# Cross-attention and channel-mix FFN on eight cores: projections and mixed channels in plain fp32, with weight sums on TensorE, 128-row products, packed keys and new orders

## The chip, the cores and the metric

One Trainium2 chip, all eight NeuronCores. Each core computes 4 of the 32 batches with its own copy of the weights; the cores exchange nothing. The metric is device time in microseconds of the slowest core.

## The reference

For each batch of 256 tokens x (256 channels), 77 keys y and a key mask:

```
z  = layernorm(x)
xp = relu(z W^T + b);  yp = relu(y W^T + b)
x1 = x + softmax(xp yp^T, masked) y
z  = layernorm(x1);  zp = z shifted by one token (zero first)
r  = sigmoid((mu_r z + (1 - mu_r) zp) W_r^T)
k  = (mu_k z + (1 - mu_k) zp) W_k^T
out = x1 + r * (relu(k)^2 W_v^T)
```

Everything is float32.

## The kernel before

A core's work is four batches (b = 0 to 3) of two token tiles (t = 0, 1) of 128; channels are two chunks (c, e) of 128. Each engine has one list of calls written out by hand, and semaphores tie them together. No planner is involved: an instruction waits its turn on its engine, then for its semaphores.

SyncE (L172 to L196) issues all large loads first, one queue: w of the first projection (XP), xT0, x0, w_nat (a second copy of that weight), yT, xT1, x1, xT2, x2, y, xT3, x3, WK, WR, WV. Then the outputs. POOL issues two small loads, columns (biases and mixing factors) and mask.

A *split* product is three products: the operand is cut into a high part (type fp32r, a cast) and a low part (a subtraction), and parts3 (L697) adds hi*hi, hi*lo, lo*hi. A *plain* product is one fp32 instruction, which the trace records as two passes. Casts are made by ScalarE and VectorE (inputs_high, weight_high, mix_high, keys_high, square_high), low parts by POOL and VectorE (inputs_low, weight_low, mix_low, value_low, keys_low). Before, the projections of x (project_x, kinds HH, LH, HL, after a zeroing product) and y (project_y), the r channel (channel_r) and the value product (channel_kv) are split; the k channel (channel_k) is plain for batches 0, 2, 3 (PLAIN_K, L25).

The first layernorm isn't applied to x. The raw x is projected, and add_mean_bias (L733) adds std*b - mean*rowsum(W) by a product of 6 rows: ms_rows (mean and std in parts, transposed by transpose_ms, written by rows_ms) and wb_rows (weight sums by ScalarE's weight_sums from w_nat, and bias; transpose_wb, rows_wb). relu_u makes xp; relu_yp makes yp. The scores are left multiplied by std, and the exponentials divide by it. Each score tile first gets a one-row product with the mask (L765), then four fp32 passes (L767). VectorE takes the greatest value (greatest, scale_greatest), ScalarE the exponentials, TensorE transposes them (transpose_prob), copy_probT moves them, attend multiplies by y, residual1 gives x1. Then stats2, moments2, add_eps2, POOL's spread2 (1/std), norm2, transpose_z, scale_z and add_before (token shift), the channels, relu_k, square_k, value product, tanh_r, gate, residual2, output.

The first ten products (L858, WARM) multiply zeros. TensorE's list stands at L860 to L912, ScalarE's at L397 on, VectorE's at L603 on, POOL's at L271 on. Eight PSUM banks are shared in turn; a wait on an earlier reader stands ahead of each reuse.

## Time and profile before

| | us |
|---|---|
| median of 3 runs | 63.14 (62.64 to 64.08) |
| the profiled execution | 62.36 |
| its span, slowest core (3) | 60.7 |
| spans of the eight cores | 58.2 to 60.7 |
| TensorE products busy | 49.6 (82%) |
| VectorE busy | 42.0 (69%) |
| POOL busy | 30.7 (51%) |
| ScalarE busy | 30.2 (50%) |
| read from HBM | 4.04 MB |

The span goes from the first to the last instruction of a core; the execution's own time is 1.66 us longer. Times within a view are counted from the span's start. Engines: PE is TensorE's products, PEld its weight loads, DVE is VectorE, ACT is ScalarE, POOL is GpSimd, SPq is SyncE's DMA queue. Groups overlap, so busy times don't add up to the span.

### The profile page before, as it was taken

The page shows a single profiled execution, that of the slowest core. Times are in us where ns is not written, and L with a number is a line of the kernel's source. Part 1 is how long each engine was busy: PE and PEld are TensorE (multiplying, and loading weights), DVE is VectorE, ACT ScalarE, POOL GpSimd, SP SyncE. Part 2 cuts the span into 40 slices and gives each one's busy share as a digit, 9 for nine tenths or more (in the row PEclk, how much of TensorE's full clock was granted, in tenths as well). Part 3 has the DMA queues.
Part 4 walks back from the last instruction along what each step waited for, and adds up shares of the span by engine and source line. Part 5 has one row for each costly group of instructions (what it writes and reads, how often), then busy time and mean ns, then how long its engine had stood idle before and what let it go on. Part 6 is the DMA issues. An engine that isn't in the chain of part 4 may idle for free.

```text
span 60.7 us, 1302 instructions; the slowest of 8 cores (58.2 to 60.7 us)
## 1 busy us (share of the span) xinstructions
PE 49.6 (82%) x304; PEld 40.9 (67%) x304; DVE 42.0 (69%) x121; ACT 30.2 (50%) x76; POOL 30.7 (51%) x51
## 2 busy tenths in 40 slices
...
GB/s 0 174 244 68 200 302 336 352 273 273 271 155 16 16 0 5 0 0 0 5 0 0 0 0 0 11 0 5 0 0 0 0 0 0 0 39 144 166 185 167
DMA packets 2895, 5.17 MB, mean 85 GB/s; under 512 B 379, under 2 KB 635, under 8 KB 2888
## 3 DMA queue, kind: packets, MB, share of 16 engines
...
q8 instruction: 3, 0.05, 0.4%
...
HBM read 4.04 MB, written 1.05 MB: 84 GB/s over the span
## 4 chain that ended last, share of the span: by engine, by line
PE 57%; DMA 12%; DVE 8%; issue 8%; ACT 3%; SPq 3%; DVEq 2%; POOL 2%; ACTq 0%; POOLq 0%
DMA yT<-y_feat 12%; PE bank L814 9%; PE bank L730 7%; PE bank L767 6%; PE bank L700 5%; PE bank L747 5%; PE bank L702 5%; PE bank L701 5%; PE bank L783 4%; PE bank L737 3%; DVE xn L545 2%; PE bank L775 2%; DVE exp_bias L513 2%; PE bank L797 2%; POOL rstd L243 2%
## 5 line engine op out<-in xcount | busy, mean ns | idle before, releaser
L259 POOL TENSOR_TENSOR mix_r_lo<-mix_r,mix_r_hi 128x512 fp32r<-128x512 f32 x3 | 3.8, 1271 | 8.1 <-DVE mix_r_hi L560 4.2
L474 DVE BATCH_NORM_STATS2 bn<-x 128x6 f32<-128x256 f32 x8 | 3.0, 418 | 5.7 <-DMA x<-x_tok 5.6
L814 PE MATMUL bank<-mix_k,w 128*128 128x256 f32 x24 | 5.6, 382 | 0.0
L767 PE MATMUL bank<-yp,xp 128*128 128x77 f32 x32 | 5.4, 290 | 0.0
L858 PE MATMUL bank<-zeros 128*128 128x512 bf16 x10 | 3.8, 560 | 1.7 <-POOL zeros L200 1.7
L214 POOL TENSOR_TENSOR xT_lo<-xT,xT_hi 128x512 fp32r<-128x512 f32 x3 | 3.8, 1273 | 2.3 <-DVE ve L485 2.3
L814 PEld LDWEIGHTS bank<-mix_k,w 128*128 128x128 f32 x24 | 4.4, 190 | 0.7 <-issue 0.2
L269 POOL TENSOR_TENSOR w_lo<-w,w_hi 128x512 fp32r<-128x512 f32 x3 | 4.2, 1402 | 1.3 <-DVE w_hi L460 1.3
L225 POOL TENSOR_TENSOR mv<-ve,half 128x2 f32<-128x2 f32 x4 | 2.8, 697 | 4.0 <-DVE ve L485 4.0
L265 POOL TENSOR_TENSOR k_lo<-k_act,k_hi 128x512 fp32r<-128x512 f32 x3 | 3.9, 1288 | 1.9 <-DVE k_act L569 1.9
L700 PE MATMUL bank<-w_hi,mix_r_hi 128*128 128x256 f32 x16 | 4.8, 297 | 0.0
L700 PE MATMUL bank<-w_hi,k_hi 128*128 128x256 f32 x16 | 4.7, 294 | 0.0
L371 ACT ACTIVATE mix_k<-bank,cols 128x256 f32<-128x256 f32 x8 | 3.4, 480 | 2.6 <-PE bank L797 2.6
L243 POOL TENSOR_TENSOR rstd<-ve,neg_half 128x2 f32<-128x2 f32 x4 | 3.1, 782 | 2.8 <-DVE ve L540 2.8
L701 PE MATMUL bank<-w_lo,k_hi 128*128 128x256 f32 x16 | 4.5, 281 | 0.0
L702 PE MATMUL bank<-w_hi,k_lo 128*128 128x256 f32 x16 | 4.5, 280 | 0.0
L702 PE MATMUL bank<-w_hi,mix_r_lo 128*128 128x256 f32 x16 | 4.5, 280 | 0.0
L701 PE MATMUL bank<-w_lo,mix_r_hi 128*128 128x256 f32 x16 | 4.5, 279 | 0.0
L767 PEld LDWEIGHTS bank<-yp,xp 128*128 128x128 f32 x32 | 4.2, 190 | 0.4
L338 ACT ACTIVATE xp<-bank 128x512 f32<-128x512 f32 x4 | 2.4, 593 | 4.0 <-PE bank L737 4.0
L545 DVE TENSOR_SCALAR xn<-x,mv,rstd 128x256 f32<-128x256 f32 x6 | 3.9, 675 | 0.7 <-POOL rstd L243 0.7
L783 PE MATMUL bank<-y,probT 77*128 77x256 f32 x16 | 4.1, 378 | 0.0
...
## 6 DMA issues: line engine op xcount, KB each, us to landing
...
```

What stands on the lines that cost most here:

```text
L214: pool.tensor_tensor(xT_lo[:, b], xT[:, b], xT_hi[:, b].bitcast(F32), ALU.subtract).then_inc(xT_lo_ready[b], 1)
L243: pool.tensor_tensor(rstd2[:, q], ve2[:, q], neg_half[:, q], ALU.pow).then_inc(rstd2_ready, 1)
L265: pool.tensor_tensor(k_lo[:, b], k_act[:, b], k_hi[:, b].bitcast(F32), ALU.subtract).then_inc(k_lo_ready[b], 1)
L269: pool.tensor_tensor(w_lo[:, m], w[:, m], w_hi[:, m].bitcast(F32), ALU.subtract).then_inc(w_lo_ready[m], 1)
L545: dve.tensor_scalar(xn2[:, g, :], x1[:, g, :], mv2[:, g, 0:1], rstd2[:, g:g + 1], ALU.subtract, ALU.mult).then_inc(xn2_ready[g], 1)
L700: pe.matmul(o, st_hi(c), mv_hi(c), start=(c == 0), stop=False)
L701: pe.matmul(o, st_hi(c), mv_lo(c), start=False, stop=False)
L702: i = pe.matmul(o, st_lo(c), mv_hi(c), start=False, stop=(c == chunks - 1))
L730: pe.matmul(u_bank[b][:, e * L:(e + 1) * L], kind[0][:, XP, c, e * P:(e + 1) * P], kind[1][:, b, c], start=False, stop=False)
L767: i = pe.matmul(o, xp[:, c, b * L + t * P:b * L + (t + 1) * P], yp[:, c, b * K:(b + 1) * K], start=False, stop=(c == C - 1))
L783: i = pe.matmul(by_tile(attn_bank[b])[:, t, :], probT[:, TB * b + t, :], y[:, b, :], start=True, stop=True)
L814: i = pe.matmul(o, w[:, WK, c, q], mix[K_][:, b, c], start=(c == 0), stop=(c == C - 1))
```

## The change

It does these things:
- Projections of x and y, and the k and r channels for all batches, are plain; their high and low parts go. Only the value product stays split. Its weight's high part moves from VectorE to ScalarE.
- Weight sums come from a product of the weight with a tile of -1 (sum_weights); the copy w_rows isn't loaded.
- Tiles of 6, 77 or 96 rows are padded with zeros to 128: mean-and-bias product, transposes, attention.
- Keys, columns and mask are one load (keys_in). The mask is written for two batches at a time by open_scores, one product of 308 columns; for batches 2 and 3 the mean-and-bias product comes first in project_x.
- Some evictions move from ScalarE to VectorE (rows_wb, relu_u(1), copy_probT(0) and (2)), rows_ms(2) and square_k(2) move to ScalarE; shift2 moves to VectorE; POOL takes square_k(3) and last sums one tile at a time.
- Loads and all engines' lists have new orders.

The diff, cut to its core, with common indentation taken off:

```diff
+KEYS = YT + COLS + MASK
+PLAIN_X, PLAIN_K, PLAIN_R = (0, 1, 2, 3), (0, 1, 2, 3), (0, 1, 2, 3)
+MEAN_LAST = (0, 1)
...
+y = sb("y", [P, NB, D])
...
+wb_parts = sb("wb_parts", [P, C, P])
+wb_rows = sb("wb_rows", [P, D], F32R)
+ms_parts = sb("ms_parts", [P, T, P])
+ms_rows = sb("ms_rows", [P, NB, L], F32R)
...
+sp.dma_start(keys[:, :], keys_in).then_inc(yT_loaded, 16)
+sp.dma_start(x[:, tiles(1)], x_tok[1]).then_inc(x_loaded[1], 16)
 sp.dma_start(xT[:, 0], x_feat[0]).then_inc(xT_loaded[0], 16)
-sp.dma_start(x[:, tiles(0)], x_tok[0]).then_inc(x_loaded[0], 16)
-sp.dma_start(w_nat[:, :, :], w_rows).then_inc(w_nat_loaded, 16)
-sp.dma_start(yT[:, :, :], y_feat).then_inc(yT_loaded, 16)
+sp.dma_start(x[:, tiles(2)], x_tok[2]).then_inc(x_loaded[2], 16)
+sp.dma_start(x[:, tiles(3)], x_tok[3]).then_inc(x_loaded[3], 16)
 sp.dma_start(xT[:, 1], x_feat[1]).then_inc(xT_loaded[1], 16)
-sp.dma_start(x[:, tiles(1)], x_tok[1]).then_inc(x_loaded[1], 16)
+sp.dma_start(w[:, WK], w_in[WK]).then_inc(w_loaded[WK], 16)
+sp.dma_start(xT[:, 3], x_feat[3]).then_inc(xT_loaded[3], 16)
+sp.dma_start(w[:, WV], w_in[WV]).then_inc(w_loaded[WV], 16)
+sp.wait_ge(y_pad_ready, 1)
+sp.dma_start(y[0:K], y_tok).then_inc(y_loaded, 16)
 sp.dma_start(xT[:, 2], x_feat[2]).then_inc(xT_loaded[2], 16)
...
 sp.dma_start(w[:, WR], w_in[WR]).then_inc(w_loaded[WR], 16)
-sp.dma_start(w[:, WV], w_in[WV]).then_inc(w_loaded[WV], 16)
...
+    for g in range(TB * b, TB * b + TB):
+        sp.wait_ge(out_ready[g], 1)
     sp.dma_start(out[b], gated[:, tiles(b)]).then_inc(stored, 16)
...
 pool.memset(zeros[:, :], 0.0).then_inc(zeros_ready, 1)
-pool.dma_start(cols[:, :, :], columns).then_inc(cols_loaded, 16)
-pool.dma_start(mask_u8[:, :], mask).then_inc(mask_loaded, 16)
+pool.memset(minus_one[:, :], -1.0).then_inc(minus_one_ready, 1)
+pool.memset(fill_zeros[:, :], 0.0).then_inc(fill_ready, 1)
...
+pool.memset(prob[:, :, K:], 0.0).then_inc(prob_pad_ready, 1)
...
+def square_k(b):
+    pool.wait_ge(relu_ready, b + 1)
...
+def residual2(b, t):
+    g = TB * b + t
+    pool.wait_ge(gated_ready, g + 1)
+    pool.tensor_tensor(gated[:, g, :], th[:, g, :], x1[:, g, :], ALU.add).then_inc(out_ready[g], 1)
...
-    pool.tensor_tensor(w_lo[:, m], w[:, m], w_hi[:, m].bitcast(F32), ALU.subtract).then_inc(w_lo_ready[m], 1)
-weight_low(XP)
-inputs_low(0)
 std1_of(0)
+parts_ms(0)
 low_wb()
-parts_ms(0)
-inputs_low(1)
 std1_of(1)
 parts_ms(1)
-inputs_low(3)
 std1_of(2)
+std1_of(3)
 parts_ms(2)
-std1_of(3)
 parts_ms(3)
-weight_low(WK)
-weight_low(WR)
 spread2(0)
-shift2_of(0)
 spread2(1)
-mix_low(0, R_)
-mix_low(1, K_)
-mix_low(1, R_)
 spread2(2)
-shift2_of(2)
 value_low(0)
 spread2(3)
+residual2(0, 0)
 value_low(1)
-mix_low(2, R_)
-value_low(2)
-residual2(2)
+residual2(0, 1)
+square_k(3)
+residual2(1, 0)
+residual2(1, 1)
+residual2(2, 1)
+residual2(3, 0)
...
-        act.activation(xn2[:, c, :], w_nat[:, c, :], ACT.Copy, scale=-1.0,
-                       accum_out=wb[:, c, 0:1]).then_inc(wb_ready, 1)
...
+    act.wait_ge(w_sum_done, 1)
+    act.activation(wb[:, :, 0], wb_bank[:, D:].rearrange("p (c n) -> p c n", c=C)[:, :, 0], ACT.Copy).then_inc(wb_ready, 1)
...
+def value_weight_high():
+    act.wait_ge(w_loaded[WV], 16)
+    act.activation(w_hi[:, WV], w[:, WV], ACT.Copy, scale=0.5).then_inc(w_hi_ready[WV], 1)
...
-inputs_high(0)
 weight_sums()
+rows_ms(0)
 high_wb()
-inputs_high(1)
-rows_wb()
-rows_ms(0)
 relu_yp(0)
+rows_ms(1)
 relu_yp(1)
 relu_u(0)
-rows_ms(1)
-relu_u(1)
+value_weight_high()
+rows_ms(2)
 exponentials(0)
-copy_probT(0)
 exponentials(1)
+relu_u(2)
 copy_probT(1)
 rows_ms(3)
-relu_u(2)
+exponentials(2)
 norm2(0, 1)
 relu_u(3)
-scale_z(0, K_)
-scale_z(0, R_)
-exponentials(2)
-scale_z(1, K_)
-scale_z(1, R_)
-copy_probT(2)
+scale_z(0)
 exponentials(3)
-mix_high(1, K_)
+scale_z(1)
 copy_probT(3)
-mix_high(1, R_)
+tanh_r(0)
 relu_k(0)
-tanh_r(0)
+square_high(0)
 square_k(0)
-square_high(0)
 relu_k(1)
-norm2(2, 1)
+scale_z(2)
 square_high(1)
-scale_z(2, K_)
-scale_z(2, R_)
-scale_z(3, K_)
-scale_z(3, R_)
-tanh_r(1)
-mix_high(2, R_)
+scale_z(3)
 relu_k(2)
 square_high(2)
+square_k(2)
 relu_k(3)
-square_k(3)
+tanh_r(1)
+tanh_r(2)
 square_high(3)
...
+dve.memset(y[P // 2:, :, :], 0.0).then_inc(y_pad_ready, 1)
...
+    dve.wait_ge(yT_loaded, 16)
+    for t in range(TB):
+        dve.tensor_scalar(mask_row[:, :, t], mask_u8.rearrange("o (b k) -> o b k", k=K), -3e38, 3e38,
+                          ALU.mult, ALU.mult).then_inc(mask_ready, 1)
...
-def mix_low(b, i):
-    dve.wait_ge(mix_hi_ready[i][b], 1)
-    dve.tensor_tensor(mix_lo[i][:, b], mix[i][:, b], mix_hi[i][:, b].bitcast(F32),
-                      ALU.subtract).then_inc(mix_lo_ready[i][b], 1)
...
+def shift2_of(b):
+    q = tiles(b)
+    dve.wait_ge(rstd2_ready, b + 1)
+    dve.scalar_tensor_tensor(shift2[:, q], mv2[:, q, 0], -1.0, rstd2[:, q], ALU.mult, ALU.mult).then_inc(shift2_ready[b], 1)
...
-def mix_high(b, i):
-    dve.wait_ge(mix_ready[i][b], C)
-    dve.tensor_copy(mix_hi[i][:, b], mix[i][:, b]).then_inc(mix_hi_ready[i][b], 1)
...
-def keys_low():
-    dve.wait_ge(yT_hi_ready, 1)
-    dve.tensor_tensor(yT_lo[:, :, :], yT[:, :, :], yT_hi[:, :, :].bitcast(F32), ALU.subtract).then_inc(yT_lo_ready, 1)
+def rows_wb():
+    dve.wait_ge(wbT_done, 1)
+    dve.tensor_copy(wb_rows[:, :], wb_bank[:, 0:D]).then_inc(wb_rows_ready, 1)
+def relu_u(b):
+    dve.wait_ge(u_done, b + 1)
+    dve.tensor_scalar(xp[:, :, b * L:(b + 1) * L], u_bank[b][:, :].rearrange("p (c l) -> p c l", c=C), 0.0, None,
+                      ALU.max).then_inc(xp_ready[b], 1)
+def copy_probT(b):
+    dve.wait_ge(probT_done, b + 1)
+    dve.tensor_copy(probT[:, tiles(b)],
+                    probT_bank[b][:, 0:L].rearrange("k (t p) -> k t p", p=P)).then_inc(probT_ready[b], 1)
...
-weight_high(XP)
 stats1(0)
 moments1(0)
 add_eps1(0)
-keys_high()
-keys_low()
+prepare_mask()
 stats1(1)
 moments1(1)
 add_eps1(1)
+invert_std1(0)
+rows_wb()
 stats1(2)
 moments1(2)
+stats1(3)
+add_eps1(2)
+moments1(3)
+add_eps1(3)
+relu_u(1)
+greatest(0)
+scale_greatest(0)
+value_weight_low()
+greatest(1)
+invert_sum(0)
 rest_of_mu()
-prepare_mask()
-invert_std1(0)
-inputs_high(2)
-inputs_high(3)
-add_eps1(2)
 invert_std1(1)
-stats1(3)
-greatest(0)
-moments1(3)
-scale_greatest(0)
-weight_high(WK)
-inputs_low(2)
-add_eps1(3)
-greatest(1)
+scale_greatest(1)
+copy_probT(0)
 invert_std1(2)
-scale_greatest(1)
-invert_sum(0)
-weight_high(WR)
-rows_ms(2)
-value_weight_high()
+invert_std1(3)
 invert_sum(1)
 residual1(0)
 stats2(0)
 moments2(0)
+greatest(2)
 add_eps2(0)
+scale_greatest(2)
 residual1(1)
+shift2_of(0)
 norm2(0, 0)
 stats2(1)
 moments2(1)
 add_eps2(1)
-greatest(2)
-value_weight_low()
-scale_greatest(2)
-for t in range(TB):
-    norm2(1, t)
-invert_std1(3)
+invert_sum(2)
+copy_probT(2)
+norm2(1, 1)
+norm2(1, 0)
+add_before(0, R_)
 greatest(3)
+scale_greatest(3)
 add_before(0, K_)
-scale_greatest(3)
-add_before(0, R_)
-mix_high(0, R_)
-invert_sum(2)
-add_before(1, K_)
-add_before(1, R_)
 residual1(2)
 stats2(2)
-invert_sum(3)
 moments2(2)
 add_eps2(2)
+invert_sum(3)
+add_before(1, K_)
+norm2(2, 0)
+norm2(2, 1)
+add_before(1, R_)
 residual1(3)
 stats2(3)
 moments2(3)
-norm2(2, 0)
 add_eps2(3)
+norm2(3, 1)
+norm2(3, 0)
+add_before(2, K_)
 square_k(1)
-for t in range(TB):
-    norm2(3, t)
-add_before(2, K_)
+gate(0, 0)
 add_before(2, R_)
 add_before(3, K_)
+gate(0, 1)
 add_before(3, R_)
-mix_high(3, R_)
-mix_low(3, R_)
-square_k(2)
-for t in range(TB):
-    gate(0, t)
-for t in range(TB):
-    residual2(0, t)
+value_low(2)
+gate(1, 0)
+gate(1, 1)
+gate(2, 0)
 value_low(3)
-for t in range(TB):
-    gate(1, t)
-for t in range(TB):
-    residual2(1, t)
-for t in range(TB):
-    gate(2, t)
+residual2(2, 0)
+gate(2, 1)
 gate(3, 0)
 gate(3, 1)
-residual2(3, 0)
 residual2(3, 1)
...
+def sum_weights():
+    pe.wait_ge(minus_one_ready, 1)
+    pe.wait_ge(w_loaded[XP], 16)
+    for e in range(C):
+        for c in range(C):
+            i = pe.matmul(wb_bank[:, D + e * P:D + (e + 1) * P], w[:, XP, c, e * P:(e + 1) * P], minus_one[:, :],
+                          start=(c == 0), stop=(c == C - 1))
+    i.then_inc(w_sum_done, 1)
...
-def project_x(b, kind):
-    if kind is HH:
...
+def project_x(b):
+    if b in PLAIN_X:
+        pe.wait_ge(w_loaded[XP], 16)
+        pe.wait_ge(xT_loaded[b], 16)
...
+    mean_first = b not in MEAN_LAST
+    if mean_first:
+        pe.wait_ge(wb_rows_ready, 1)
+        pe.wait_ge(ms_rows_ready[b], 1)
     for e in range(C):
+        o, q = u_bank[b][:, e * L:(e + 1) * L], slice(e * P, (e + 1) * P)
+        if mean_first:
+            pe.matmul(o, wb_rows[:, q], ms_rows[:, b, :], start=(e == 0), stop=False, skip_group_check=True)
         for c in range(C):
-            pe.matmul(u_bank[b][:, e * L:(e + 1) * L], kind[0][:, XP, c, e * P:(e + 1) * P], kind[1][:, b, c],
-                      start=False, stop=False)
+            if b in PLAIN_X:
+                i = pe.matmul(o, w[:, XP, c, q], xT[:, b, c], start=(c == 0 and e == 0 and not mean_first), stop=(c == C - 1),
+                              skip_group_check=True)
...
+    if mean_first:
+        i.then_inc(u_done, 1)
...
-def project_y(passes):
-    for ws, ys in passes:
-        pe.wait_ge(yT_lo_ready if ys is yT_lo else yT_hi_ready, 1)
-        for e in range(C):
-            for c in range(C):
-                i = pe.matmul(yp_bank[e][:, 0:NB * K], ws[:, XP, c, e * P:(e + 1) * P], ys[:, c],
-                              start=(c == 0 and ws is w_hi and ys is yT_hi), stop=(c == C - 1 and ys is yT_lo))
-            if ys is yT_lo:
-                i.then_inc(yp_done, 1)
+def project_y(e):
+    pe.wait_ge(w_loaded[XP], 16)
+    pe.wait_ge(yT_loaded, 16)
+    for c in range(C):
+        i = pe.matmul(yp_bank[e][:, 0:NB * K], w[:, XP, c, e * P:(e + 1) * P], yT[:, c],
+                      start=(c == 0), stop=(c == C - 1))
+    i.then_inc(yp_done, 1)
+def open_scores(j):
+    pe.wait_ge(ones_ready, 1)
+    pe.wait_ge(mask_ready, TB)
+    pe.matmul(sc_bank[j][:, 0:2 * TB * K], ones[:, :], mask_row[:, 2 * j:2 * j + 2], start=True, stop=True)
...
     pe.wait_ge(xp_ready[b], 1)
     for t in range(TB):
-        o = sc_bank[b][:, t * K:(t + 1) * K]
-        pe.matmul(o, ones[:, :], mask_row[:, b * K:(b + 1) * K], start=True, stop=False)
         for c in range(C):
-            i = pe.matmul(o, xp[:, c, b * L + t * P:b * L + (t + 1) * P], yp[:, c, b * K:(b + 1) * K],
-                          start=False, stop=(c == C - 1))
+            i = pe.matmul(sc_tile(b, t), xp[:, c, b * L + t * P:b * L + (t + 1) * P],
+                          yp[:, c, b * K:(b + 1) * K], start=False, stop=(c == C - 1), skip_group_check=True)
...
@@ -857,57 +819,49 @@
 for _ in range(WARM):
     i = pe.matmul(bank[0][:, :], zeros[:, 0:P], zeros[:, :], start=True, stop=True)
 i.then_inc(warmed, 1)
-project_x(0, HH)
-project_x(0, LH)
-project_x(0, HL)
-project_y(((w_hi, yT_hi),))
+sum_weights()
+transpose_ms(0)
+project_y(0)
+project_y(1)
 transpose_wb()
-project_y(((w_lo, yT_hi),))
-transpose_ms(0)
-project_y(((w_hi, yT_lo),))
-project_x(1, HH)
+project_x(0)
+transpose_ms(1)
 add_mean_bias(0)
-project_x(1, LH)
-project_x(1, HL)
-transpose_ms(1)
+project_x(1)
+add_mean_bias(1)
+open_scores(0)
 scores(0)
-add_mean_bias(1)
-project_x(2, HH)
-project_x(2, LH)
+transpose_ms(2)
+open_scores(1)
 scores(1)
 transpose_prob(0)
-transpose_ms(2)
-project_x(3, HH)
+project_x(2)
 attend(0)
+transpose_prob(1)
+scores(2)
 transpose_ms(3)
-transpose_prob(1)
-project_x(3, HL)
-project_x(2, HL)
 attend(1)
-add_mean_bias(2)
-project_x(3, LH)
-add_mean_bias(3)
-scores(2)
+project_x(3)
 transpose_z(0)
+transpose_prob(2)
 scores(3)
+attend(2)
 transpose_z(1)
-transpose_prob(2)
+channel_r(0)
+transpose_prob(3)
 channel_k(0)
-attend(2)
-transpose_prob(3)
-channel_r(0)
 attend(3)
 channel_k(1)
+transpose_z(2)
 channel_r(1)
-transpose_z(2)
 channel_kv(0)
 transpose_z(3)
+channel_k(2)
+channel_r(2)
+channel_k(3)
 channel_kv(1)
-channel_k(2)
-channel_k(3)
-channel_r(2)
+channel_kv(2)
 channel_r(3)
```

Further edits of the same kind: ms_parts, wb_parts, prob and probT reads take 128 rows; columns and mask are views of the keys' tile (waits on yT_loaded); prepare_mask writes two copies of the mask; one semaphore per batch or tile where a counter stood.

## Rows read from the trace of the kernel before

**Rows 1.** Spans and mean granted clock by core.
```profile
core 3: 60.7 us, clock 0.961
core 4: 58.2 us, clock 0.993
```

**Rows 2.** TensorE's waits: engine, line, releaser, us in total, times, longest.
```profile
PE bank L747 <- DVE yT_hi L469: 3.1, 1, 3.1
```

**Rows 3.** Timeline, core 3: first users of five loads (start, us; idle before).
```profile
8.39 0.75 DVE L474 BATCH_NORM_STATS2 bn<-x 128x6 f32<-128x256 f32 x2 [3.92 <-DMA x<-x_tok]
...
10.45 0.48 DVE L469 CAST yT_hi<-yT 128x616 fp32r<-128x616 f32 x1 [0.73 <-DMA yT<-y_feat]
...
11.34 0.63 ACT L316 ACTIVATE xT_hi<-xT 128x512 fp32r<-128x512 f32 x1 [0.89 <-DMA xT<-x_feat]
...
14.80 0.76 DVE L474 BATCH_NORM_STATS2 bn<-x 128x6 f32<-128x256 f32 x2 [1.29 <-DMA x<-x_tok]
...
16.86 0.43 DVE L452 CAST xT_hi<-xT 128x512 fp32r<-128x512 f32 x1 [0.29 <-DMA xT<-x_feat]
```

**Rows 4.** Windows, core 3, then TensorE's of core 5: busy, granted clock, DMA.
```profile
11.10:15.20 4.10, 4.10 (x18) 3.75 (x19) 2.32 (x8) 2.10 (x5) 3.42 (x8) 0.58 1.04 294
...
16.00:20.00 4.00, 4.00 (x21) 0.68 0.27 98
20.00:24.00 4.00, 4.00 (x19) 0.50 0.01 2
```

**Rows 5.** Chain of work, core 3: start, us, what.
```profile
15.26 0.47 PE bank L730 x4
15.73 0.43 PE bank L737 x2
...
17.52 0.14 PE bank L765
17.66 0.60 PE bank L767 x4
...
19.42 0.32 PE bank L725
...
26.53 0.86 PE bank L783 x4
...
30.30 0.45 PE bank L797 x4
...
47.25 3.45 PE bank L814 x16
```

**Rows 6.** Timeline of TensorE, core 3: starts and ends of stages, waits.
```profile
17.45 0.20 PE L765 MATMUL bank<-mask_row,ones 1*128 1x77 bf16 x1
...
24.71 0.70 PE L775 MATMUL bank<-ident,prob 128*77 128x128 f32 x2 [0.33 <-ACT prob L349]
...
32.94 0.70 PE L775 MATMUL bank<-ident,prob 128*77 128x128 f32 x2 [0.30 <-ACT prob L349]
...
44.94 0.73 PE L797 MATMUL bank<-ident,xn 128*128 128x128 f32 x4 [0.48 <-DVE xn L545]
...
56.34 0.28 PE L702 MATMUL bank<-w_hi,k_lo 128*128 128x256 f32 x1
```

**Rows 7.** Timeline at the end, core 3.
```profile
57.07 1.11 DVE L591 TENSOR_TENSOR xp<-th,x 128x256 f32<-128x256 f32 x2
```

**Rows 8.** Groups by line, core 3: busy us, mean ns, idle before.
```profile
L214 POOL TENSOR_TENSOR xT_lo<-xT,xT_hi 128x512 fp32r<-128x512 f32 x3 | 3.8, 1273 | 2.3 <-DVE ve L485 2.3
...
L349 ACT ACTIVATE prob<-bank,exp_bias,rstd 128x77 f32<-128x77 f32 x8 | 3.3, 426 | 1.2 <-DVE exp_bias L513 1.2
...
L354 ACT ACTIVATE probT<-bank 77x256 f32<-77x256 f32 x4 | 1.5, 386 | 2.4 <-PE bank L775 2.4
...
L505 DVE TENSOR_REDUCE neg_max<-bank 128x2 f32<-128x154 f32 x4 | 1.3, 318 | 2.7 <-PE bank L767 2.7
...
L320 ACT ACTIVATE ms_rows<-bank 6x256 fp32r<-6x256 f32 x3 | 1.1, 368 | 1.8 <-PE bank L717 1.8
```

More of the change, by code:

```diff
@@ L550, in add_before @@
                 dve.wait_ge(rest_mu_ready, 1)
[L551 to L552 removed]
+                dve.wait_ge(scaled_ready[b], 2 * C)
                 for c in range(C):
```

200 lines of the change are left out of this document (73 added, 127 removed).

## The prediction

> **What bounds the kernel now.** I read four views in turn. First the spans by core: core 3 is the slowest with 60.7 us, core 4 needs 58.2 [rows 1]. Second the waits of TensorE: its only long one is for the keys, 3.1 us [rows 2]; later ones are under 0.5 us [rows 6]. Third the timeline of the loads: 4 MB come in until about 18 us, in the order in which SyncE issues them, so what TensorE may do before that is set by place in the queue [rows 3]. Fourth the granted clock: core 3 has a mean of 0.58 over 11.10 to 15.20 us, so 4.1 x 0.42 / 0.5 = 3.4 us at the lower level (1.2 GHz), behind the wait for the keys; core 5 has 0.68 and 0.50 over 16 to 24 us, so 6.6 us at that level, later and with the engine busy [rows 4]. The mean clocks are 0.961 on core 3 and 0.993 on core 4, the shortest span [rows 1]. So the reader is to see three stages: to 17.45 us (core 3, first product of the first scores) the loads and the clock decide; from there to 56.62 us (56.34 + 0.28) TensorE goes from group to group nearly without a break [rows 6]; then 4.1 us of gate, sum and store [rows 7].
>
> How much of the middle stage is work? I take the spacing of products while they run back to back [rows 5]: a split product of 256 columns 0.47/4 = 0.118 us; a pass of a plain fp32 product of 256 columns 3.45/16 = 0.216 (a plain product is two passes in the trace); one pass of scores 0.60/4 = 0.15; the mask row 0.14; a mean-and-bias product with 6 rows 0.43/2 = 0.215; a zeroing 0.32; an attention pass 0.86/4 = 0.217, a transpose 0.45/4 = 0.11. After 17.45 us stand: scores 4 x 1.48 = 5.9; mean and bias 3 x 0.43 = 1.3; two zeroings 0.6; 24 split passes of x 2.8; transposes of moments and probabilities 6 x 0.22 = 1.3; attention 16 x 0.217 = 3.5; transposes of z 1.8; k 24 x 0.216 + 12 x 0.118 = 6.6; r and value 96 x 0.118 = 11.3. Sum 35.2 of 39.2 us. The other 4.0 us are stalls and restarts, largest at the probability transposes (24.71, 32.94) and at those of z (44.94, and its like at 42.28) [rows 6].
>
> **The change part by part.**
>
> *Middle stage, TensorE's work.* Scores lose their eight mask products (4 x 1.20 = 4.8); one opening product over 308 columns is added in this stage. Its cost isn't in the trace: 0.14 us if time goes by instruction, 0.56 if by columns; I take 0.28, a guess between them. Zeroings go. Two batches of x: 16 x 0.216 = 3.5. Mean and bias for two batches, 4 products; now 128 rows instead of 6. Between 0.118 (the 128-row product of the same width and type) and 0.215 (the 6-row one) I take 0.118: 0.5. Transposes and attention as before (1.3, 3.5, 1.8): attention's 77 rows become 128, but its 77-row passes already take 0.217, like 128-row plain passes. k and r all plain: 64 x 0.216 = 13.8. Value 5.7. Sum 35.1, term **-0.1 us**. The dearer plain products (1.73 against 1.41 us, 7 of them changed in this stage: +2.2) are paid by mask, zeroing and mean products, and no more. Bounds: -0.3 to +0.8.
>
> The six-row product at 0.215 against 0.118 at 128 rows is a row of this trace [rows 5]. The Trainium skill ("TensorE: Matmul & The Clock Gate", "Why this matters for your kernels") says that a lone product of 32 rows takes the time of one of 128. By it the padding brings nothing, and the sum would be 0.4 us higher; the trace does not agree, 1.8 to 1.
>
> A plain product costs 1.73/1.41 = 1.22 of a split one in the rows [rows 5]. The Trainium skill ("FP8 and Floating Point Precision", "TensorE Precision Notes") gives true fp32 four passes through the array, where the split makes three; taken as 1.33 a plain product would need 1.88 us, the ten of this stage 1.5 us more, and the forecast would be 61.3. The trace agrees only in part: its two recorded passes are 8 x 0.216 = 1.73, and the split ones don't reach their share.
>
> *Load stage.* New order: x0, w, keys (now with columns and mask), x1, xT0, x2, x3, xT1, WK, xT3, WV, y, xT2, WR; the 256 KB copy w_rows goes, and two POOL issues. By place in bytes [rows 3]: 786 KB had come at 8.39 us, 1363 at 10.45, 1625 at 11.34, 2412 at 14.80, 2989 by 16.86. So keys (878 KB, 358 of them their own) come at 8.7, xT0 (1402) at 10.6, xT1 (2188) at 13.8, WV (2975) at 16.8, xT2 (3552) at 18. TensorE starts the keys' projection at 8.8, not 11.08, as no cast (0.5) stands ahead of it; the weight sums (8 passes of 0.15, fp32, 128 columns) and the first moment transposes lie before it, beside the loads, at no cost. Then: y 8 x 0.26 = 2.1, two pairs of transposes 0.4, x0 1.7, mean 0.24, x1 1.7, mean 0.24, opening 0.28: 6.7 us. Without a fall of the clock x1 waits for xT1: scores at 13.8 + 1.73 + 0.24 + 0.28 = 16.05. With a fall like core 3's (3.4 us at half, 1.7 lost [rows 4]): 8.8 + 6.7 + 1.7 = 17.25. TensorE is idle or sparse from about 6.6 to 8.8, where before it was busy until 8.0 and then idle, so I count on a fall: 17.45 to 17.25, **-0.2 us**. Moving x0's projection from 5.4 us to behind the keys is what eats the earlier keys. Two waits are new here. SyncE waits for VectorE's memset of y's padding ahead of y, with xT2 and WR queued behind; VectorE is through with its memsets at some 3.5 us (0.9 us for 1024 columns, by the 768 of before) and SyncE gets there at about 6.5, so 0. ScalarE's second keys' relu stands behind rows_ms(1), which TensorE gives only after x0: it delays yp to 13.2 us, still ahead of scores(0). Wider evictions (128 rows for 6) I cost at nothing: ScalarE's copy of 256 columns takes 0.37 us from 6 rows and 0.39 from 77 [rows 8]. Bounds: -1.4 (no fall) to +1.4 (6.6 us at half as on core 5: 8.8 + 6.7 + 3.3 = 18.8).
>
> *Middle stage, stalls.* Gone are, by rows of their kind, POOL's low parts (10 operations of some 1.27 us, by the row of three of them [rows 8]), and the casts and low parts that ScalarE and VectorE made. Added: a relu, two copies, a row copy and a shift on VectorE; WV's high part on ScalarE. By my count VectorE falls from 42 to about 36 us of work, POOL from 30.7 to about 18. So behind the four stalls there is no longer a queue: probabilities follow scores by (greatest 0.32 and two exponentials of 0.43 [rows 8], and one small operation) some 1.4 to 1.5 us with handovers, and the new order puts after scores(0), scores(1) 1.2 + transposes; after scores(1), x2's 2.0 and attention 0.87; after scores(2), x3. The z transposes get x3, channel work or attention ahead of them. Walking the new order with these durations I find each input ready ahead of its product by 0.3 us or more, with three thin places. (a) ScalarE makes WV's high part before rows_ms(2) and exponentials(0): with WV at 16.8 these come at 17.5 and 17.9, the first transpose is possible at 19.0, TensorE wants it at 18.3 to 20: 0 to 0.7; VectorE's low part of WV waits for it too, with greatest(1) behind. x2's projection waits for xT2 at 18 and for rows_ms(2), its mean now first, with attention queued behind it. (b) channel_r(0) directly behind z(1): scale 1.5, add 0.9 for batch 0 are only just done. (c) value_low(3) sits behind gate(2,0), which waits for the value product of batch 2; cover is channel_r(3), 1.7 us; without it the end moves 1.2 us. I leave 0.8 for restarts and 0.7 for these: 4.0 to 1.5, **-2.5 us**. Bounds: 0 to -3.5; nearest are the restarts that stay even where nothing waits (0.1 to 0.2 us each, a dozen groups).
>
> *End.* Before, VectorE made both last sums itself, 57.07 to 58.18, while POOL ran one of 512 columns [rows 7]. Now POOL takes (3,0) early and VectorE only (3,1), 0.37 us: **-0.55 us** (0 to -0.75). Output stores before that are as before and hidden.
>
> **Sum.** -0.2 - 0.1 - 2.5 - 0.55 = -3.35 us. The profiled execution took 62.36 us with a span of 60.7 (1.66 around it): 57.35 and 59.0. The median shown is 63.14, 0.78 above the profiled run, so the forecast is **59.8 us**.
>
> **Rivals.**
> 1. *The clock stays low through the load stage (slower).* Place: from the keys to scores(0). TensorE is sparse from 6.6 to 8.8 us and may wait again before xT0 and xT1; if it stays at 1.2 GHz all along, 6.7 us of work take 13.5: scores at 22.3, +4.8. Then +4.8 - 0.1 - 2.5 - 0.55 = +1.65: 64.8 us. It decides from scores(0) later than 17.45 + 3.15 = 20.6. For it: core 5's 6.6 us at half under full work. Against: core 3's clock came back after 3.4 us [rows 4].
> 2. *The stalls stay.* The new order trades one handover for another ((a) to (c) and their like): -0.2 - 0.1 - 0.55 = -0.85, 62.3 us, no measurable change. For it: of the 4.0 us only 1.6 are waits with a name (0.33, 0.30, 0.48 and the like at 42.28, 0.44) [rows 6]; the rest is restarts, which a leaner VectorE doesn't remove.
> 3. *No fall on the slowest core*: scores at 16.05, -1.4 - 0.1 - 2.5 - 0.55 = -4.55: 58.6 us. For it: core 4's clock and span [rows 1]. Against: the slowest of eight counts.
>
> **How the numbers follow.** Forecast 0.60 (own range 58.8 to 61.3, the stall term's), rival 3 0.14, rival 2 0.17, rival 1 0.09. The range 57.8 to 62.7 goes from below rival 3 to above rival 2 and leaves rival 1 out. About 2% is what a measurement tells from no change: below 61.9 faster, above 64.4 slower. Faster: 0.14 + 0.57 + 0.05 of rival 2 = 0.76; slower 0.07; within 0.17.
>
> **What would show it.** Keys' projection at about 8.8 us; scores(0) between 16 and 17.6; a plain x product with 0.216 spacing and mean products with 0.118; TensorE's end 35 to 37 us after scores(0); no named wait over 0.5 us after 20 us; last store 3.5 us after TensorE's end. Wrong if scores(0) starts after 18.5 us, if the middle stage takes over 38 us, or if mean products stay at 0.215.

## The result, and the profile after

After the change the median is 58.6 us (58.33 to 60.52, 4 runs), beside 63.34 us (62.64 to 64.08, 4 runs) for the kernel before: the ratio is 0.930, 95% interval 0.916 to 0.944, faster. The profiled execution took 58.36 us with a span of 56.8 us. The forecast was 59.8 us, the range 57.8 to 62.7; 58.6 is also the very number of the third rival, no fall on the slowest core. In some executions (one each of the kernel after, e11 and e12 below, three of e9's five) two to four cores of one die stood between 0.83 and 0.92 of the clock together and set the time, which the edits don't explain; the ratio leaves these out, and others over 1.5% above the fastest, while medians and counts of cores hold all.

The spans by core are read first, as in [rows 1]:

```profile
core 1: 54.3 us, clock 0.998
...
core 3: 55.6 us, clock 1.000
...
core 6: 56.8 us, clock 0.968
core 7: 56.2 us, clock 0.995
```

Only core 6 has a low clock; the other seven are at 0.989 or more. Before, seven of the eight were under 0.97, and [rows 1] show one of them and the one that was not. The page of the slowest core, its busy times and its clock in 40 slices of 1.42 us:

```profile
PE 49.8 (88%) x262; PEld 39.9 (70%) x262; DVE 34.8 (61%) x112; ACT 25.7 (45%) x65; POOL 17.7 (31%) x43
...
PEclk9999999999999755999999999999999999999999
```

TensorE is as long busy as before (49.6), VectorE fell from 42.0 to 34.8, POOL from 30.7 to 17.7. There is one fall left, slices 14 to 16. The windows around it, on core 6 and then on core 3, which has none (columns: span, then busy time of PE, PEld, DVE, ACT, POOL with counts, granted clock, DMA share, GB/s), set against [rows 4]:

```profile
15.90:18.90 3.00, 2.62 (x20) 2.15 (x19) 1.84 (x5) 1.58 (x5) 0.00 (x0) 1.00 0.25 87
18.90:22.00 3.10, 3.02 (x8) 2.22 (x9) 1.37 (x9) 1.19 (x6) 0.00 (x0) 0.52 0.03 8
```

```profile
15.90:18.90 3.00, 2.65 (x20) 2.16 (x19) 1.83 (x5) 1.54 (x5) 0.20 (x1) 1.00 0.36 112
18.90:22.00 3.10, 2.79 (x13) 2.29 (x14) 1.40 (x9) 1.23 (x6) 0.00 (x0) 1.00 0.02 5
```

The reader is to see that both cores do the same 20 products in the first window, and that in the second one core is at 0.52, so at the lower level (1.2 GHz) nearly all along, and gets 8 products recorded where the other gets 13. What TensorE did before doesn't tell the two apart.

TensorE's timeline on core 6, beside [rows 6] (start, duration of the group, and in brackets the idle time ahead with its releaser):

```profile
8.28 2.31 PE L710 MATMUL bank<-keys,w 128*128 128x308 f32 x8 [0.73 <-DMA keys<-keys_in]
10.43 0.38 PE L658 MATMUL bank<-ident,wb_parts 128*128 128x128 f32 x2
10.65 1.95 PE L688 MATMUL bank<-xT,w 128*128 128x256 f32 x8
...
13.55 1.97 PE L688 MATMUL bank<-xT,w 128*128 128x256 f32 x8 [0.46 <-DMA xT<-x_feat]
15.16 0.59 PE L702 MATMUL bank<-ms_rows,wb_rows 128*128 128x256 f32 x2
...
15.91 1.11 PE L729 MATMUL bank<-yp,xp 128*128 128x77 f32 x8
...
18.93 0.84 PE L738 MATMUL bank<-ident,prob 128*128 128x128 f32 x2 [0.41 <-ACT prob L329]
...
53.24 0.27 PE L642 MATMUL bank<-w_hi,k_lo 128*128 128x256 f32 x1
```

The keys' projection starts at 8.28 (11.08 before, 7.8 to 9.8 over the cores, 8.8 forecast). Then come the loads' one remaining wait, 0.46 us for xT1, the first scores at 15.91, and the last product's end at 53.51. TensorE's waits in all, in place of [rows 2]:

```profile
PE bank L710 <- DMA keys<-keys_in: 0.7, 1, 0.7
...
PE bank L688 <- DMA xT<-x_feat: 0.5, 1, 0.5
PE bank L738 <- ACT prob L329: 0.4, 1, 0.4
```

The 3.1 us for the keys have become 0.7, and no wait is over 0.5 us after 20 us. The mean product is seen best in the chain of core 3, beside [rows 5]:

```profile
20.17 0.86 PE bank L688 x4
21.15 0.86 PE bank L688 x4
...
25.02 0.12 PE bank L685
25.14 0.86 PE bank L688 x4
```

A 128-row mean product takes 0.12 us (0.215 before), as forecast. The end, where [rows 7] stood:

```profile
53.52 0.73 POOL L262 TENSOR_TENSOR xp<-th,x 128x256 f32<-128x256 f32 x1 [0.34 <-DVE th L541]
53.62 0.42 DVE L541 SCALAR_TENSOR_TENSOR th<-th,bank 128x256 f32<-128x256 f32 x1 [0.25 <-PE bank L642]
54.15 0.42 DVE L547 TENSOR_TENSOR xp<-th,x 128x256 f32<-128x256 f32 x1
54.32 0.81 SPq L208 DMA_DIRECT2D out<-xp  x2
```

One VectorE sum of 0.42 stands behind the last gate, and the span ends 3.29 us after TensorE (4.08 before).

Cut at the first scores and at TensorE's end, the slowest cores compare thus:

| | before, core 3 | after, core 6 | before, core 4 (no fall) | after, core 3 (no fall) |
|---|---|---|---|---|
| first scores | 17.59 | 15.91 | 15.57 | 15.94 |
| from there to TensorE's end | 39.03 | 37.60 | 38.57 | 36.32 |
| from there to the span's end | 4.08 | 3.29 | 4.06 | 3.34 |
| span | 60.7 | 56.8 | 58.2 | 55.6 |

On cores without a fall the first stage gains nothing (+0.4 here; the eight cores after lie at 14.7 to 16.6), the middle gains 2.25, the end 0.7. The rest of the gain is that the slowest core falls less. This can be told from all executions by taking the cores with a mean clock of 0.985 or more as free of a fall: before they have a median span of 58.10 us (37 of 168 cores, in the 21 executions of the kernel before that were run beside the experiments), after 55.35 (24 of 32). The slowest core of an execution has 61.9 before and 57.05 after. So of the 4.85 us between the slowest cores 2.75 are the shorter program, and 2.1 are falls: 3.8 us above a core without one before, 1.7 after. The program's part is firm, the falls' part is not: between the five fastest executions before and the three fastest after, the slowest cores have 60.8 and 56.8, and 1.25 of these 4.0 us are falls.

### The profile page after: what moved, and what is told of

It is laid out like the page before. It is cut to its first block, busy times and chain, and to the rows that moved or that the text cites. A ratio compares the mean times of both kernels' runs of the same rounds, so it can differ in the third digit from the quotient of the medians.

```text
span 56.8 us, 1149 instructions; the slowest of 8 cores (54.3 to 56.8 us)
## 1 busy us (share of the span) xinstructions
PE 49.8 (88%) x262; PEld 39.9 (70%) x262; DVE 34.8 (61%) x112; ACT 25.7 (45%) x65; POOL 17.7 (31%) x43
## 4 chain that ended last, share of the span: by engine, by line
PE 67%; DMA 16%; SPq 5%; issue 3%; DVE 2%; ACT 1%; DVEq 0%; ACTq 0%
DMA xT<-x_feat 16%; PE bank L795 12%; PE bank L776 12%; PE bank L688 11%; PE bank L745 6%; PE bank L729 5%; PE bank L759 3%; PE bank L640 3%; PE bank L642 3%; PE bank L641 3%; PE bank L738 3%; PE bank L685 2%; ACT prob L329 1%; DVE th L541 1%; SPq L193 1%
## 5 line engine op out<-in xcount | busy, mean ns | idle before, releaser
L688 PE MATMUL bank<-xT,w 128*128 128x256 f32 x32 | 9.1, 421 | 0.5 <-DMA xT<-x_feat 0.5
L795 PE MATMUL bank<-w,mix_r 128*128 128x256 f32 x32 | 7.6, 381 | 0.0
L688 PEld LDWEIGHTS bank<-xT,w 128*128 128x128 f32 x32 | 6.4, 217 | 1.5 <-issue 0.6
L795 PEld LDWEIGHTS bank<-w,mix_r 128*128 128x128 f32 x32 | 5.8, 190 | 0.9
L262 POOL TENSOR_TENSOR xp<-th,x 128x256 f32<-128x256 f32 x6 | 4.4, 736 | 5.0 <-DVE th L541 5.0
L541 DVE SCALAR_TENSOR_TENSOR th<-th,bank 128x256 f32<-128x256 f32 x8 | 3.3, 417 | 3.7 <-PE bank L642 3.7
L475 DVE SCALAR_TENSOR_TENSOR x<-bank,inv_sum,x 128x256 f32<-128x256 f32 x8 | 3.5, 477 | 3.1 <-PE bank L745 3.1
L329 ACT ACTIVATE prob<-bank,exp_bias,rstd 128x77 f32<-128x77 f32 x8 | 3.3, 412 | 4.0 <-DVE exp_bias L464 4.0
L745 PE MATMUL bank<-y,probT 128*128 128x256 f32 x16 | 4.2, 382 | 0.0
L351 ACT ACTIVATE mix_k<-bank,keys 128x256 f32<-128x256 f32 x8 | 3.3, 471 | 1.4 <-PE bank L759 1.4
```

The costliest lines, as they stand in the source:

```text
L262: pool.tensor_tensor(gated[:, g, :], th[:, g, :], x1[:, g, :], ALU.add).then_inc(out_ready[g], 1)
L329: act.activation(prob[:, g, 0:K], sc_tile(b, t), ACT.Exp, scale=rstd1[:, g:g + 1], bias=exp_bias[:, g:g + 1], accum_out=prob_sum[:, g:g + ...
L541: dve.scalar_tensor_tensor(th[:, g, :], th[:, g, :], 1.0, by_tile(kv_bank[b][t])[:, t, :], ALU.add, ALU.mult).then_inc(gated_ready, 1)
L688: i = pe.matmul(o, w[:, XP, c, q], xT[:, b, c], start=(c == 0 and e == 0 and not mean_first), stop=(c == C - 1), skip_group_check=True)
L745: i = pe.matmul(by_tile(attn_bank[b])[:, t, :], probT[:, TB * b + t, :], y[:, b, :], start=True, stop=True)
L795: i = pe.matmul(o, mix[R_][:, b, c, q], w[:, WR, c], start=(c == 0), stop=(c == C - 1))
```

## The experiments

The theory after this look had four parts: the middle stage is shorter because VectorE and POOL have less queued; mean products are cheaper with 128 rows; falls of the clock in the load stage and early middle set the slowest core, and any order that leaves fewer of them wins time; the new split of the last sums shortens the end. The rivals: the stalls went with the new order and not with the work taken away; the falls are chance, and one of eight cores will always have one; the padding is worth nothing. A core "without a fall" is one at 0.985 or more. Middle stage means from the first scores to TensorE's end. This table holds all runs; the kernel before, run beside them, had 63.5 us (e1 to e4), 63.7 (e5 to e8) and 63.4 (e9 to e12).

| run | median us | cores at 0.985 or more, their median span | cores under 0.975 | slowest core |
|---|---|---|---|---|
| before, all | 63.3 to 63.7 | 37 of 168, 58.10 | 129 | 61.9 |
| after | 58.6 | 24 of 32, 55.35 | 8 | 57.05 |
| e1_plain_dead | 64.81 | 11 of 48, 58.50 | 36 | 62.65 |
| e2_plain_lean | 63.30 | 16 of 32, 57.80 | 14 | 60.95 |
| e3_fill | 62.93 | 12 of 32, 58.50 | 16 | 61.3 |
| e4_rows128 | 64.11 | 8 of 40, 57.95 | 32 | 62.5 |
| e5_after_again | 58.91 | 25 of 32, 54.70 | 7 | 57.35 |
| e6_six_rows | 61.53 | 21 of 40, 56.30 | 19 | 60.0 |
| e7_x0_early | 59.16 | 17 of 48, 54.80 | 31 | 57.6 |
| e8_prob0_later | 57.14 | 32 of 32, 54.70 | 0 | 55.55 |
| e9_fill_after | 62.91 | 32 of 40, 55.40 | 8 | 61.4 |
| e10_fill_before | 63.31 | 30 of 40, 58.95 | 6 | 61.7 |
| e11_xT2_sooner | 57.61 | 30 of 32, 55.00 | 2 | 56.05 |
| e12_old_end | 58.42 | 32 of 40, 55.20 | 8 | 56.9 |

**e1, e2: plain products in the kernel before.** The first makes k and r plain for all batches and leaves the casts and low parts in, unused. The second takes them out.

```diff
-PLAIN_K, PLAIN_R = (0, 2, 3), ()
+PLAIN_K, PLAIN_R = (0, 1, 2, 3), (0, 1, 2, 3)
# e2 also, in ScalarE's, VectorE's and POOL's lists:
-weight_high(WK)
-weight_high(WR)
-weight_low(WK)
-weight_low(WR)
...
-mix_high(1, K_)
-mix_low(1, K_)
```

> The kernel before with k and r plain for all batches; the casts and low parts of the mixed channels are still made, but nothing reads them. Five products more are plain, each 1.73 against 1.41 us: +1.6 us of TensorE work. My theory (TensorE's own products set the middle stage, and the engines behind it are only partly why it waits): 64.0 to 65.0 us, +1 to +2.5%. Rival (the waits for casts and low parts cost more than the products): 62.5 to 63.3 us, same or a little faster, since TensorE no longer waits for any low part of a mixed channel.

> As the run with dead casts, but without the casts and low parts of the mixed channels and of the k and r weights (7 operations of POOL, 3 of ScalarE, 6 of VectorE). Theory of the forecast (relief of the other engines shortens TensorE's stalls by 2.5 us of 4.0 and pays for the dearer products): 62.0 to 62.8 us, 1.5 to 2 us below the run with dead casts. Rival (the stalls come from the order of the lists, not from load on the engines): within 0.5 us of the run with dead casts.

On cores without a fall the middle stage is 38.57 us before, 38.9 in e1, 38.2 in e2. e1 adds five plain channel products for split ones, 5 x 0.32 = 1.6 us of TensorE's work, and costs 0.3: 1.3 us of stalls went, though all parts were still made. Where they went is seen at the transposes of z of batches 2 and 3. Before, core 4:

```profile
39.78 0.63 PE L797 MATMUL bank<-ident,xn 128*128 128x128 f32 x4 [0.45 <-DVE xn L545]
...
42.43 0.73 PE L797 MATMUL bank<-ident,xn 128*128 128x128 f32 x4 [0.46 <-DVE xn L545]
```

and e1, core 3:

```profile
40.02 0.60 PE L797 MATMUL bank<-ident,xn 128*128 128x128 f32 x4
...
42.33 0.73 PE L797 MATMUL bank<-ident,xn 128*128 128x128 f32 x4 [0.29 <-DVE xn L545]
```

In both TensorE waits for VectorE's normalized z of batch 3 and gets it at the same time, 42.4. Three of the five dearer products, 0.96 us of work, stand ahead of that point, so they cost nothing: they fill time in which TensorE had waited for z. Only the other 0.3 us of the 1.3 can be due to products that no longer wait for high and low parts. e2's lighter queues gave 0.7 more (1.2 on the cores whose only fall lies in the load stage: 39.4 to 38.2, as there probabilities were waited for too). Between work (35.2 + 1.6 = 36.8) and 38.2 lie 1.4 us of stalls, and after the change 1.2 (36.32 - 35.1). So the stalls, 3.4 us before, 2.1 in e1, 1.4 in e2 and 1.2 after, had mostly gone before the new order came, and what separates e2 from the kernel after, 38.2 to 36.3, is for the most part TensorE's own work (36.8 to 35.1). The times as wholes, 64.81 and 63.30, say little: their executions lie 2.4 us above the span where all other kernels have 1.5 to 1.7, for which I have no cause.

**e4, e6: rows of the mean product.** e4 pads in the kernel before; e6 takes the padding out of the kernel after.

```diff
# e4, on before
-PAD = 96
+PAD = 128
-wb_rows = sb("wb_rows", [ROWS, D], F32R)
+wb_rows = sb("wb_rows", [PAD, D], F32R)
# e6, on after
-wb_rows = sb("wb_rows", [P, D], F32R)
-ms_rows = sb("ms_rows", [P, NB, L], F32R)
+wb_rows = sb("wb_rows", [ROWS, D], F32R)
+ms_rows = sb("ms_rows", [ROWS, NB, L], F32R)
```

> The kernel before with the moments, weight sums and the mean-and-bias product padded from 6 rows to 128. If 128 rows run at 0.118 us against 0.215 (rows of both profiles), three pairs in the middle stage save 0.6 us: 62.6 to 62.9 us, 1% faster. Rival (rows don't matter, something else made the changed kernel's pair cheaper): pair stays at 0.43 us, 63.1 to 63.5 us.

> The changed kernel with the mean-and-bias product over 6 rows again, all else kept. If rows set the rate (0.215 against 0.118 us), the pair goes back to 0.43 us; two pairs stand in the middle stage and one or two on the way to the first scores: +0.4 to +0.7 us of span. Rival (rows don't matter): pair at 0.24 us, no difference.

In e4 the pair takes 0.28 us in the chain where it took 0.43, and the middle stage on the two cores without a fall 38.15 and 37.99 against 38.57, so 0.4 to 0.6 less. e6 gives back more than forecast: 36.30 to 37.45, 1.15 us for four products that cost 0.10 more each. The chain shows why. e6, core 0:

```profile
19.06 0.35 PE bank L685
19.41 1.06 PE bank L688 x4
20.47 0.31 PE bank L685
20.78 1.06 PE bank L688 x4
```

and the kernel after, run beside it, core 0:

```profile
18.60 0.35 PE bank L685
18.95 0.86 PE bank L688 x4
19.82 0.12 PE bank L685
19.93 0.86 PE bank L688 x4
```

The 6-row product is dearer by 0.19 us in its second place, and each group of four plain passes that follows one by another 0.20, though nothing in the group changed. Batch 3's two products repeat it. Why the group slows is not shown. e6's whole time is 2.6 us above e5's, of which 1.6 are the program (56.30 against 54.70 on cores without a fall) and the rest falls (19 of 40 cores). e4's whole time shows no gain at all (64.11, forecast 62.6 to 62.9): 32 of its 40 cores fell.

**e3, e10: keep TensorE busy in the kernel before.** Zero products are extra work, whose result nobody reads. e3 puts ten into the wait for the keys; e10 adds two at each of three later places.

```diff
 project_x(0, HL)
+for _ in range(10):
+    pe.matmul(bank[7][:, :], zeros[:, 0:P], zeros[:, :], start=True, stop=True)
# e10 also, ahead of transpose_prob(1), behind scores(2), behind transpose_z(1):
+for _ in range(2):
+    pe.matmul(bank[...][:, :], zeros[:, 0:P], zeros[:, :], start=True, stop=True)
```

> The kernel before with ten products of zeros (512 columns each, some 2.2 us) put behind x0's projection, in TensorE's wait for the keys. Clock theory (what the changed kernel gained beyond the forecast is that the clock no longer falls; a fall costs 2 us and is brought on by the idle stretch before the keys): clock 0.99 or more on at least six cores, 61.0 to 61.6 us, 3% faster. Rival (the fall comes anyway, later, from the stretches of scores with few columns, as on cores 2, 5 and 6 of the kernel before): clock about 0.95 on most cores, 63.0 to 63.6 us, same.

> The kernel before with the ten products of zeros ahead of the keys and six more in its middle stage (two ahead of the transposes of batch 1's probabilities, two behind scores(2), two behind the transposes of z of batch 1). If the falls are what separates its slowest core from its others: at most a quarter of the cores under 0.975, span 58.5 to 59.5 on the slowest core, 60.2 to 61.2 us against some 63.5. Rival (fillers only push the falls elsewhere and cost their 1.3 us): 63.0 to 64.5 us.

In e3's profile no core falls before the scores, while four of eight did before. But two fall later. The clock digits of its slowest core, in slices of 1.5 us:

```profile
PEclk9999999999999999999555579999999999999996
```

The reader is to see that the early fall is gone and another stands in slices 20 to 24, from 29 us on. The median is 62.93 us, 0.6 under the kernel before. e10 then removes nearly all: 6 of 40 cores under 0.975, against 129 of 168. Yet its ratio is 1.001, interval 0.985 to 1.017: the fillers lengthen the span of a core without a fall by 0.85 us (58.10 to 58.95), and in each of the five executions one or two cores of eight still fall, and set the time. So most falls can be removed by filling, and here it didn't pay, as it was done with added products.

**e5: the kernel after again,** unchanged, for the next three.

> The changed kernel once more, as the base for the three runs beside it: 58.3 to 59.0 us, no fall of the clock on most cores (0.985 or more), and 55.0 to 55.6 us of span on those.

58.91 us; 7 of 32 cores under 0.975, the others at 54.70. It is the base of e6 to e8.

**e7: x0's projection ahead of the keys' again.** Loads, TensorE and ScalarE are put in that order.

```diff
# loads: w, xT0, x0, keys, x1, xT1, x2, xT2, x3, WV, y, xT3, WK, WR
# TensorE:
 sum_weights()
-transpose_ms(0)
+project_x(0)
 project_y(0)
 project_y(1)
+transpose_ms(0)
 transpose_wb()
-project_x(0)
+project_x(1)
 transpose_ms(1)
 add_mean_bias(0)
-project_x(1)
 add_mean_bias(1)
```

> The changed kernel with loads in the order w, xT0, x0, keys, x1, xT1, x2, xT2, x3, WV, y, xT3, WK, WR, and x0's projection directly behind the weight sums, in the wait for the keys. By the bytes queued, keys come some 0.4 to 0.9 us later, but 1.7 us of x0's work are done by then: scores(0) at 14.8 to 15.2 us instead of 15.9, span 54.3 to 54.9 on cores without a fall, 1 us less. Rival (the arrival of x1's moments or of xT1 decides, whichever comes first in the queue): scores(0) at 15.7 to 16.3, same time. Second rival: the clock falls more often, as TensorE is then idle in one piece before the keys: more cores under 0.975, up to 2 us slower.

The first scores come at 14.7 to 15.4 us (median 14.9 of eight cores) beside 14.5 to 16.6 (median 15.3) in e5: 0.4 gained of the 1 us expected, and the second don't follow. TensorE on core 3, then the operation of VectorE that decides:

```profile
14.90 1.11 PE L729 MATMUL bank<-yp,xp 128*128 128x77 f32 x8
16.54 0.41 PE L666 MATMUL bank<-ident,ms_parts 128*128 128x128 f32 x2 [0.52 <-POOL ms_parts L247]
...
17.14 1.09 PE L729 MATMUL bank<-yp,xp 128*128 128x77 f32 x8
```

```profile
13.37 0.75 DVE L427 BATCH_NORM_STATS2 bn<-x 128x6 f32<-128x256 f32 x2 [0.20 <-DMA x<-x_tok]
```

The transposes of batch 2's moments, behind the first scores, wait for POOL's parts. These need add_eps1(2), which stands behind the statistics of x3 in VectorE's list, and x3 now comes later: its statistics start at 13.37, beside 11.96 on core 3 of e5. The second scores are at 17.14, beside 16.53 there, and the span without a fall is unchanged (54.80, 54.70). 31 of 48 cores fell; the slowest core and the median are 0.25 us worse, which is no measurable difference. An earlier start at one place bought a wait at the next, and more falls.

**e8: x2's projection ahead of the transposes of the first probabilities.**

```diff
 scores(1)
-transpose_prob(0)
 project_x(2)
+transpose_prob(0)
+transpose_prob(1)
 attend(0)
-transpose_prob(1)
```

> The changed kernel with x2's projection ahead of the transposes of batch 0's probabilities, which in the profile wait 0.4 us for the exponentials; attention of batch 0 then follows its transposes with only those of batch 1 between. If a wait is only moved (attention waits for the copy of the transposed probabilities, 0.4 us and a handover): same within 0.2 us of span. If the wait is filled: 0.3 to 0.5 us less.

TensorE's waits on core 0:

```profile
PE bank L685 <- DMA xT<-x_feat: 0.5, 1, 0.5
PE bank L745 <- DVE probT L533: 0.5, 1, 0.5
```

The wait of 0.4 us for the probabilities has gone, and two others of 0.5 have come, for xT2 and for attention's operand. Four cores have these and take 36.6 to 36.7 us for the middle stage, four have neither and take 36.0, beside 36.3 in e5; the span of a core without a fall stays 54.70. Yet the median is 57.14 us (57.00 to 57.22), 1.8 below e5 on the same chip: not one of 32 cores fell. The whole gain is the clock, for e5's one execution without a fall took 57.09 us: the order didn't make the fastest execution faster, it made it the rule, in four executions against one of four. By its median this is the best version that was run.

**e9, e11: the same place, two other ways.** e9 puts two zero products (extra work) ahead of transpose_prob(0) in the kernel after. e11 is e8 with xT2 loaded sooner.

```diff
# e9
 scores(1)
+for _ in range(2):
+    pe.matmul(bank[2][:, :], zeros[:, 0:P], zeros[:, :], start=True, stop=True)
# e11, on e8: loads behind x3
-xT1, WK, xT3, WV, y, xT2, WR
+xT1, WV, xT2, y, xT3, WK, WR
```

> The changed kernel with two products of zeros (512 columns, 0.43 us together) behind scores(1), in the wait of 0.4 us for the exponentials; order and all else kept. Clock theory (the late fall follows the stretch of scores, which has few columns; fill it and the clock stays up): no core under 0.975 in nearly all executions, 57.0 to 57.4 us, as with x2 ahead of the transposes. Rival (that run was faster by its order, not by the clock): 7 or 8 of 32 cores fall as before, 58.3 to 59.0 us.

> The kernel with x2 ahead of the transposes, with xT2's load moved ahead of y, xT3, WK and WR (the profile of that run has x2 waiting 0.4 to 0.5 us for xT2). The wait goes, the transposes then come right after the exponentials: 0.3 to 0.5 us less than its 57.14, 56.7 to 56.9 us. Rival (the wait moves to the exponentials of batch 1 or to y): same within 0.2 us.

In three of e9's five executions two cores at 0.85 set the time, hence the median of 62.91; the other two gave 57.60 and 59.76. Of its 34 cores outside these six, two were under 0.975, against 11 of 60 in the kernel after and e5 (15 of 64 with the four cores at 0.91). That lies in the direction of the clock theory, but two cores against an expected six are too few to settle it. In e11 no core outside the one pair at 0.85 fell (30 of 30); its other executions gave 56.91, 57.04 and 58.18, and the ratio to the kernel before, from its two fastest, is 0.912 (0.902 to 0.921). The 58.18 is no fall: its slowest core has 56.6 us at a clock of 1.000, so a core can be 1.6 us longer than the others (55.00) for another reason, which was not looked into. That repeats e8's clock on another chip, 62 cores in all without a fall. The earlier xT2 does what it was moved for: all eight cores of the profile take 36.0 us for the middle stage. That is 0.3 less than after the change; the whole times are too scattered to show it.

**e12: the last sums divided as before the change,** in the kernel after.

```diff
 # POOL
-residual2(2, 1)
-residual2(3, 0)
+residual2_both(2)        # 128x512, one operation
 # VectorE
-residual2(2, 0)
+residual2(3, 0)
 residual2(3, 1)
```

> The changed kernel with the last sums as before: POOL one of 1024 elements' worth for batch 2 (both tiles at once), VectorE both of batch 3. The forecast put the new end at -0.55 us: from TensorE's end to the end of the span 3.9 to 4.2 us instead of 3.3. Rival (the shorter end comes from elsewhere, such as the stores): 3.3 to 3.5 us.

Core 0, POOL's and VectorE's last sums:

```profile
49.95 1.30 POOL L266 TENSOR_TENSOR xp<-th,x 128x512 f32<-128x512 f32 x1 [1.02 <-DVE th L544]
```

```profile
51.82 0.75 DVE L550 TENSOR_TENSOR xp<-th,x 128x256 f32<-128x256 f32 x2
```

The end takes 3.43 to 3.61 us on the eight cores, against 3.27 to 3.43 after and 4.06 to 4.18 before. So the split is worth about 0.2 of the 0.8 us. Of the other 0.6, 0.36 is seen in these lines: POOL's 128x512 sum is over at 51.25, before VectorE's last two begin, and these take 0.75 us. Before, the same POOL sum ran from 56.29 to 57.55, beside them, and they took 1.11 [rows 7], where an earlier pair at 54.74, with POOL idle, had taken 0.74. POOL's sum can start earlier since the value product of batch 2 now stands ahead of channel_r(3); that order was not run by itself, and the last 0.2 us have no cause shown.

## Why the forecast came near, step by step

The direction was right, and 1.2 us of the gain were not forecast (59.8 against 58.6). Half of it, 0.64, is in the profiled execution (59.0 against 58.36); the other half is the 0.78 that I added for the median, which was 0.24 after the change. That the sum came so near is partly luck: between the two slowest cores the load stage gave 1.5 us more than forecast (-1.7 for -0.2) and the middle stage 1.2 less (-1.4 for -2.6, 39.03 to 37.60), as the one fall left lies in the middle stage now.

*Load stage, forecast -0.2, on the slowest core -1.7.* This is the step that failed: "TensorE is idle or sparse from about 6.6 to 8.8, where before it was busy until 8.0 and then idle, so I count on a fall". No core of the profiled execution fell there, though core 7 waited 2.44 us for the keys. Such a fall does still occur in this order of loads: in e12's profile core 1 gets the keys at 10.57 after a wait of 3.15 us, has a mean clock of 0.69 from 10.5 to 16 us, and its first scores at 19.10. So a fall was not certain, as the sum took it to be, and the length of the wait doesn't tell when it comes: before, core 1 fell behind 1.82 us and core 4 did not behind 2.38. Without a fall the forecast had 16.05 for the first scores; the trace has 15.91 on core 6 and 15.94 on core 3. That working held, with xT1 the last to come (0.46 us). The keys' projection at 8.28 (forecast 8.8) brings nothing by itself, as forecast: core 4 before had its scores at 15.57. What the third rival had said, "For it: core 4's clock and span", was the better guide, and "Against: the slowest of eight counts" was in the end worth 1.7 us over a core without a fall and not the whole 3.8 of before, for one core in four still fell (in the profiled execution after the first scores). e7 shows how near the other way was: 31 of 48 cores under 0.975 with another order of the same work.

*TensorE's work, -0.1.* By the sums of rows it held: 35.2 to 35.1, and on cores without a fall work and stalls together fell by 2.25 us (38.57 to 36.32), where -2.6 was forecast for the two. The terms behind it held too: mean product 0.12 us, forecast 0.118; opening product 0.23, forecast 0.28. The Trainium skill ("TensorE: Matmul & The Clock Gate", "Why this matters for your kernels") says that a lone product of 32 rows takes the time of one of 128. The traces here don't agree if that is read down to 6 rows (0.31 us against 0.12, e6 and e5); no run has 32. e4 measures 0.4 to 0.6 us less in the middle stage from the padding alone, e6 1.15 more from its removal; by the measurement the padding was worth more than the 0.4 us in the forecast, as the product behind also pays. The plain products at 1.73 us against 1.41, in the sum by the rows, held too (in e1 channel_k starts at 36.56 and channel_r behind it at 38.29); the chain's 0.86 for four passes is 0.216 each, two to a product, as before, and neither leaves room for the 61.3 that was worked out from a share of 1.33.

*Stalls, -2.5.* Forecast 4.0 to 1.5; the same core can't be compared, as its fall lies elsewhere. On cores without one it is 38.57 - 35.2 = 3.4 to 36.32 - 35.1 = 1.2, so -2.2. The cause named, lighter queues of VectorE and POOL, is shown for 0.7 of it (e2). Some 1.0 is another, which the forecast didn't have: the dearer plain products fill time in which TensorE had waited for z (e1), so part of their +2.2 us cost nothing and the stalls fell by the same amount. "The stalls stay", the second rival, fell. e2 has 1.4 us of stalls with 36.8 of work, and the kernel after, with the mask and zeroing products gone, took the work down.

*Thin places.* Where (a) put 0 to 0.7 us, the first transposes wait 0.41, but for another reason: WV's high part began at 15.85 us on core 6, sooner than the 16.8 forecast, and delayed nobody. The exponentials waited for VectorE, whose small operation after the greatest value starts 0.57 us behind it. (b) and (c) left no wait.

*End, -0.55, measured -0.8.* The size was near and the cause was not: "Now POOL takes (3,0) early" is 0.2 of it. I had not seen that POOL's sum of batch 2 would be out of the way of VectorE's last two, 0.36; the rest is open (e12).

*The slower rival* (clock low through the whole load stage, 64.8) did not happen in any profiled execution. The test it named was first scores later than 20.6 us; the latest seen with this order of loads are those at 19.10 in e12.
